# The last layer norm of a fused two-block network: chunk 1's centring ahead of chunk 0's variance

**Profiler page.** One profiled execution on the slowest core, in us unless ns is written; L12 is line 12 of the kernel. 1 busy time (PEld: TensorE's weight loads), 2 busy tenths in 40 slices (PEclk: granted clock), 3 DMA queues, 4 the chain that ended last, 5 costly groups with the idle time before them and its releaser, 6 DMA issues.

```text
span 132.9 us, 2729 instructions
## 1 busy us (share of the span) xinstructions
PE 121.6 (92%) x1023; PEld 63.8 (48%) x1023; DVE 83.8 (63%) x236; ACT 78.1 (59%) x164; POOL 28.3 (21%) x52
## 2 busy tenths in 40 slices
PE   6999799989999898899999997989999999999990
PEld 2464765645555342322224486867777564223230
DVE  1284499846935198495674733567874888975372
ACT  3262179994536899996765072827803667565430
POOL 0399884000000000000499000000000000184000
PEclk9999999999999999999999999999999999999999
DMA  4990000000000000000000000000000000000202
GB/s 114 432 400 12 0 0 2 5 2 0 0 0 0 5 0 0 0 0 5 0 0 0 0 0 0 5 2 0 5 5 7 0 0 0 5 0 0 79 0 79
DMA packets 1452, 3.87 MB, mean 29 GB/s; under 512 B 160, under 2 KB 544, under 8 KB 1440
## 3 DMA queue, kind: packets, MB, share of 16 engines
q1 hardware_dynamic: 1008, 3.15, 6.2%
q10 hardware_dynamic: 432, 0.56, 1.2%
HBM read 3.18 MB, written 0.52 MB: 28 GB/s over the span
## 4 chain that ended last, share of the span: by engine, by line
PE 62%; DVE 19%; ACT 11%; issue 5%; DVEq 0%; ACTq 0%
PE ps L1502 6%; PE ps L1112 6%; PE ps L1475 5%; PE ps L1134 5%; PE ps L1281 5%; PE ps L1296 4%; PE ps L1267 3%; PE ps L1428 3%; DVE neg_max L728 3%; PE ps L1125 3%; ACT probs_t L510 3%; PE ps L1364 2%; DVE probs L735 2%; PE ps L1189 2%; PE ps L1178 2%
## 5 line engine op out<-in xcount | busy, mean ns | idle before, releaser
L370 POOL CAST table<-table 128x196 bf16<-128x196 f32 (+3 forms) x16 | 8.2, 574 | 43.0 <-DVE xn L844 43.0
L416 ACT ACTIVATE sq<-ps 128x512 f32<-128x512 f32 x8 | 4.8, 599 | 15.9 <-PE ps L1112 15.9
L607 ACT ACTIVATE a_sb<-ps,moe_sb 128x512 f32<-128x512 f32 x16 | 10.1, 685 | 6.7 <-PE ps L1475 6.5
L1134 PE MATMUL ps<-idle 128*128 128x512 bf16 x43 | 12.9, 420 | 1.2 <-DVE idle L640 1.2
L837 DVE TENSOR_TENSOR windows<-h,gate_b 128x512 f32<-128x512 f32 x16 | 10.7, 734 | 4.5 <-ACT h L519 2.5
L510 ACT ACTIVATE probs_t<-ps,bn_shift,bn_scale_in 128x512 f32<-128x512 f32 x16 | 11.6, 774 | 3.1 <-PE ps L1267 3.0
L1065 DVE TENSOR_TENSOR windows<-a_sb,ps 128x512 f32<-128x512 f32 x16 | 10.2, 684 | 4.8 <-issue 4.5
L519 ACT ACTIVATE h<-ps,bn_shift,bn_scale 128x512 f32<-128x512 f32 x16 | 11.5, 769 | 2.5 <-PE ps L1281 2.4
L1117 PEld LDWEIGHTS ps<-early_sb,sq 128*128 128x128 f32 x64 | 7.8, 191 | 3.7 <-ACT sq L416 2.4
L1281 PE MATMUL ps<-probs_t,ffn_sb 64*64 64x512 f32 x64 | 8.7, 613 | 0.7 <-ACT h L519 0.7
L390 POOL TENSOR_SCALAR top<-top 128x8 f32<-128x8 f32 x1 | 0.2, 197 | 42.6 <-ACT top L612 42.6
(11 more groups left out here) (233 smaller groups left out, 237.6 us busy)
## 6 DMA issues: line engine op xcount, KB each, us to landing
ffn_sb<-in_ffn SPq DMA_DIRECT2D x1, 968.0 KB, 6.2
moe_sb<-in_moe SPq DMA_DIRECT2D x1, 718.0 KB, 8.3
x_sb<-in_x SPq DMA_DIRECT2D x2, 256.0 KB, 3.7
conv_sb<-in_conv SPq DMA_DIRECT2D x1, 490.0 KB, 7.0
early_sb<-in_early ACTq DMA_DIRECT2D x1, 288.0 KB, 4.3
out<-centred SPq DMA_DIRECT2D x1, 256.0 KB, 2.0
early_sb<-in_early ACTq DMA_DIRECT2D x1, 129.0 KB, 3.4
out<-centred ACTq DMA_DIRECT2D x1, 128.0 KB, 1.8
```

The source lines that it names most:

```text
L607: act.activation(hg[:, u, :], ps[:, MOE_Z[u // NHALF][h], :], ACT.Gelu, bias=M("b1")[:, p:p + 1]).then_inc(hg_ready, 1)
L1134: pe.matmul(ps[:, bank, :], idle[:, 0:128], idle[:, :], start=True, stop=True)
```

**Starting point.**

- device time, median of 3 runs (lowest to highest): 134.91 us (134.89 to 139.59)
- the profiled execution: 134.91 us, with a span of 132.9 us
- mean granted TensorE clock: 1.0
- PE (TensorE products) busy: 121.6 us, 92%
- DVE (VectorE) busy: 83.8 us, 63%
- ACT (ScalarE) busy: 78.1 us, 59%
- chain that ended last, by engine: PE 62%, DVE 19%, ACT 11%, issue 5%

**Task.**

```python
def _ln_t(v, eps=1e-05):
    m = jnp.mean(v, axis=-1, keepdims=True)
    s = jnp.var(v, axis=-1, keepdims=True)
    return (v - m) / jnp.sqrt(s + eps)

x = x + attention(_ln_c(x))            # block 0
t = to_tokens(x); t = t + gated_ffn(_ln_t(t)); x = from_tokens(t)
x = x + involution(_ln_c(x))           # block 1
t = to_tokens(x)
tokens = _ln_t(t)                      # the last norm; 64 channels of each token
logits = tokens @ router_w.T           # 8 experts
rw, re = top_k(softmax(logits), 2)
rw = rw / rw.sum(-1)
out = tokens                           # plus the weighted outputs of the two best experts:
for e in range(8):
    h = gelu(tokens @ w1[e] + b1[e])
    out = out + combine[:, e:e + 1] * (h @ w2[e] + b2[e])
x = from_tokens(t + out)
```

**Change tried.** On TensorE, chunk 1's centring of the last norm moves ahead of chunk 0's variance, and the run of three products of zeros ahead of chunk 1's variance becomes one of two. On ScalarE, chunk 1's square moves ahead of chunk 0's inverse root; chunk 1's copy stays behind it.

```diff
             ln_square(3, 0)
             ln_copy_out(3, 0)
+            ln_square(3, 1)
             ln_inverse_root(3, 0)
-            ln_square(3, 1)
             ln_copy_out(3, 1)
             act.wait_ge(top_ready, 1)
 
@@ (TensorE)
             involve(3)
             pe.wait_ge(in_moe, 16)
             router(0)
+            ln_centre(3, 1)
             ln_variance(3, 0)
-            ln_centre(3, 1)
-            keep_clock(2, 3)
+            keep_clock(2, 2)
             ln_variance(3, 1)
             keep_clock(2, 1)
             ln_spread(3, 0)
```

**Outcome.** Change in run time: +2.8%.

The kernel takes 139.01 us (median of 12 runs, 138.01 to 139.53). Its ratio to the kernel before is 1.0285, with a 95% interval of 1.0248 to 1.0322: it became slower by about 2.9%, or some 3.8 us. Of 12 runs of the kernel before, six took 137.31 to 140.27 us (the median of all 12 is 136.45), and the ratios leave out runs that lie over 1.5% above the fastest of the same kernel.

A forecast was written before the change was run, and what follows sets the result against it. It took a latency chain from chunk 0's router through VectorE's search, root, widening and spread to the first expert product as the bound, no single engine. Sum: 134.91 + 0.5 = 135.4 us, between 134.8 and 136.0.

The forecast's parts named there:

- The later chain: Chunk 0's variance to first expert product: variance 0.94 us later, 0.44 us absorbed by VectorE's slack, 0.5 us reaching the end.
- The moved square costs nothing: Chunk 1's square on ScalarE: needs 0.6 us, over before chunk 0's logarithm can begin, so no cost.
- TensorE merely idles about 0.9 us ahead of the spread: TensorE ahead of chunk 0's spread: idle of about 0.9 us, counted as no cost.
- side branch: TensorE's longer idle could lower its granted clock and add a microsecond or more; one chance in fifteen.
- The missing filler was not on the path: The product of zeros removed ahead of chunk 1's variance: not on the critical path, so no effect on the time.
- What chunk 1 gains ends in a wait: Chunk 1's earlier square and variance: no gain, since its root stands behind chunk 0's widening on ScalarE.

The follow-up runs named there:

- TensorE's order alone: The kernel after the change, with ScalarE's order put back (chunk 0's inverse root ahead of chunk 1's square): 139.42 us, ratio 1.0283.

**Why the prediction was wrong.**

The main cause of the loss is TensorE's clock. The change opens a pause of TensorE of 1.19 us ahead of chunk 0's spread (the four products that transpose the finished root), the granted clock falls from 1.00 to 0.50 (2.4 to 1.2 GHz) at its end, and about 6.8 us of the critical path run at half clock. With the order of the change kept and only that pause filled by five products of zeros, the kernel took 135.38 us at a clock of 1.0, against 139.01. So most of the 3.8 us or so that were lost belong to the clock: 3.6 us by these medians, 3.1 us by the traces of before and after. The kernel before doesn't hold the clock in each run either: of 25 runs, 12 had a mean clock of 1.0, and six took 137.3 to 139.3 us at 0.963 to 0.987. The change made the loss the rule; with the pause filled, all ten runs had 1.0.

- **The later chain: right.** The forecast was that chunk 0's variance comes 0.94 us later, VectorE's search absorbs 0.44 us of it and 0.5 us reach the widening. The variance came 0.95 us later (103.24 against 102.29) and the widening 0.51 us (106.29 against 105.78). The kernel with the pause filled, which keeps the new order, stood at 1.0031 of the time before (0.9988 to 1.0074), about 0.4 us; by its time alone that can't be told from zero.
- **The moved square costs nothing: right.** It ran from 103.44 to 104.04 on ScalarE, and the logarithm behind it began at 104.23, when the variance was done.
- **"TensorE merely idles about 0.9 us ahead of the spread": the step that failed.** The sum put this idle time at nothing. It was seen and even the clock was named, but as a side branch of one chance in fifteen at "a microsecond or more". The pause was 1.19 us and the clock fell in all 12 runs, as far as their mean clocks of 0.973 to 0.975 tell. Its price was 3.1 us of the profiled span (3.6 of growth less 0.5 of later chain). Four pieces of the chain show how: spread, two products of zeros, router and first expert product took 5.49 us instead of 3.00.
- **"The missing filler was not on the path": right for waits; for the clock it may matter.** This is the product of zeros that the change takes away ahead of chunk 1's variance. With it alone put back, the pause was 1.0 us, seven of ten runs still took 138.6 to 139.7 us, and three took 135.7 to 136.1 at a clock of 1.0. So the pause that the order makes is enough without the missing product, but not in every run.
- **"What chunk 1 gains ends in a wait": right, but its early end had a price.** Before, chunk 1's variance had to wait for its square and ran from 104.98 to 106.03, close up to the spread at 106.35. Nothing on the chain waited for it, and its lateness kept TensorE busy. The change made it early and the spread late, and the hole between the two is TensorE's pause.

The new order isn't needed for such a loss. With the old order and the four products of zeros around chunk 1's variance taken out, the chain up to the widening was on time, TensorE paused once for 0.69 us ahead of chunk 1's variance, the clock fell within that pause, and the kernel took 139.32 us.

The Trainium skill, "TensorE: Matmul & The Clock Gate", section "What's actually happening", says that the clock's gate follows how busy TensorE has been recently and has two states. The traces here agree: stretches stand at 1.00 or 0.50, with values between only where a change falls inside, and products of zeros that nobody reads were enough to hold 1.00.

What the kernel before showed beforehand: in the three microseconds from 104 to 107 us TensorE was idle for 0.12 us in all (busy shares of 0.96, 1.00 and 0.92), with products of zeros in its waits. A step that moves real work out of such a stretch has to be priced with the clock: the TensorE pieces of the chain behind it at nearly double length (5.49 us for 3.00, as it came out) until the clock is back. How long that takes no row of the kernel before showed; it took 6.8 us.

**What to carry to other kernels.**

When an edit moves work on TensorE between two waits, work out the pauses that it leaves and not only the chain of waits; work that is early where the next step is late leaves a hole that can cost more than the delay. Ahead of a stretch that TensorE bounds, here the expert products, fill the hole with cheap products that end just before the awaited step: here five of them, about 0.21 us each, brought 139.01 us back to 135.38. Then look at the granted clock by stretches: a busy share of 91% instead of 92% shows nothing of it.

**What the runs showed of the hardware that was not expected.**

The length of a pause doesn't decide alone. In this stretch the clock fell with one pause of 0.69 us, and with two of 0.63 and 0.30 us as the second began, while elsewhere in the kernel before a longer one left its clock row at full speed throughout. A line of that kernel's waits:

```profile
PE ps L1370 <- DVE zpad L702: 0.8, 1, 0.8
```

What TensorE did ahead differs: there, by the rows, transposes of 128 columns and four products of 256; here eight products of 16 columns, two of 512, eight or sixteen of 2 columns and at most a few products of zeros. Which of it matters wasn't tried. Nor does the fall come at one point: within the pause (the change; the old order without the products of zeros) or about a microsecond behind it (the change with the missing product put back). Once down, the clock came back only after 6.8 us with the change and with the missing product put back, and after 10.2 us with TensorE's order alone and with the old order without the products of zeros, though TensorE then worked almost without a gap.
